# Reordering the opening, the boundary between the halves and the end of attention in a fused attention and expert kernel

## What was changed

The opening takes its loads in another order (tokens first, then pieces, the first query weights and half of the mask), the first query weights land in `k_rot` and `v_tok` instead of `raw`, the first two mask parts in `soft` and `prob_t`, and the last two in `raw` later. GpSimd splits the key and value weights and VectorE the first query weights. K0, Q0a and Q0b are projected ahead of V0; the values of tick 0, the first two tiles of group 1, the last two mask parts and the last two context pieces move into tick 0. In ticks of pair 0, `add_output` of tile 0 stands ahead of `add_rotated` of the first unit. At the boundary `turn_trig` stands later in the tick, with the token tiles it delayed between the output projections. At the end the gates' softmax, the statistics of group 6 and the second bottleneck product stand behind the last attention matmuls or later, and the next to last expansion is cut in two around the last turn. Blank lines, two hunks and most unchanged lines are left out.

```diff
@@ -39,7 +39,7 @@
 SEQ = ["Q0a", "Q0b", "K0", "V0", "Q1a", "Q1b", "Q2a", "Q2b", "K1", "V1", "Q3a", "Q3b"]
-OPENING = ["K0", "V0", "Q0a", "Q0b"] + SEQ[4:]
+OPENING = ["K0", "Q0a", "Q0b", "V0"] + SEQ[4:]
@@ -221,14 +221,17 @@
...
-        piece_raw = [[raw[:, 1, :], raw[:, 2, :], k_rot_v, v_tok_v]] + [
+        piece_raw = [[raw[:, 1, :], raw[:, 2, :], raw[:, 1, :], raw[:, 2, :]]] + [
...
-        mask_raw = [o.bitcast(I32) for o in (q_rot[:, 0, :], q_rot[:, 1, :], soft_v, prob_t_v)]
+        mask_raw = [o.bitcast(I32) for o in (soft_v, prob_t_v, raw[:, 0, 0:GROUP], raw[:, 0, GROUP:2 * GROUP])]
+        first_wq = [k_rot_v, v_tok_v]
         trig_place = [[straight_v, raw[:, 0, :]], [raw[:, 2, :], raw[:, 2, :]]]
-        trig_ps = [[(y_ps[0], y_ps[1]), (soft_ps, proj_ps[2])], [(attn_ps[0], attn_ps[1])] * 2]
+        trig_ps = [[(y_ps[0], y_ps[1])] * 2, [(attn_ps[0], attn_ps[1])] * 2]
@@ -343,27 +346,39 @@
...
             sp.dma_start(pos_i[:, :], pos).then_inc(pos_landed, 16)
+            def load_mask(part):
+                for r in range(2):
+                    sp.dma_start(mask_raw[part][r * S:(r + 1) * S, :], mask[:, part * GROUP:(part + 1) * GROUP]
+                                 ).then_inc(mask_landed[part], 16)
+            def load_tokens(group):
+                for i in range(2 * group, 2 * group + 2):
+                    sp.dma_start(resid[:, 2 * i:2 * i + 2, :], x[:, 2 * i:2 * i + 2, :]).then_inc(x_landed[group], 16)
+            def load_first_wq(pair):
+                sp.dma_start(first_wq[pair], wq[pair * P:(pair + 1) * P, :]).then_inc(wq_landed[pair], 16)
+            load_tokens(0)
...
             load_piece(0, 1)
-            for i in range(2):
-                sp.dma_start(resid[:, 2 * i:2 * i + 2, :], x[:, 2 * i:2 * i + 2, :]).then_inc(x_landed[0], 16)
+            load_first_wq(0)
+            load_mask(0)
+            load_tokens(1)
+            load_first_wq(1)
+            load_mask(1)
+            sp.wait_ge(piece_lo_ready, 1)
             load_piece(0, 2)
+            sp.wait_ge(piece_lo_ready, 2)
             load_piece(0, 3)
-            sp.wait_ge(piece_lo_ready, 1)
-            load_wq(0, 0)
-            for i in range(2, 4):
-                sp.dma_start(resid[:, 2 * i:2 * i + 2, :], x[:, 2 * i:2 * i + 2, :]).then_inc(x_landed[1], 16)
-            sp.wait_ge(piece_lo_ready, 2)
-            load_wq(1, 0)
-            for part, place_ in enumerate(mask_raw):
-                for r in range(2):
-                    sp.dma_start(place_[r * S:(r + 1) * S, :], mask[:, part * GROUP:(part + 1) * GROUP]
-                                 ).then_inc(mask_landed[part], 16)
             sp.wait_ge(trig_turned, GROUPS)
+            for part in range(GROUPS, HALVES * GROUPS):
+                load_mask(part)
+            sp.wait_ge(bias_ready, HALVES * GROUPS)
             load_wo(0, 0)
-            sp.wait_ge(wq_lo_ready[0], 1)
+            sp.wait_ge(piece_lo_ready, 3)
...
             sp.dma_start(resid[:, TILES:2 * TILES, :], x[:, TILES:2 * TILES, :]).then_inc(x_rest_landed, 16)
+            sp.wait_ge(piece_lo_ready, PIECES)
@@ -435,8 +453,12 @@
...
                         wq_part(1, it + 2)
+                    if start and s == 0:
+                        piece_part(0, 2)
...
                         times_sin(name, owner)
+                    if start and s == 0:
+                        piece_part(0, 3)
@@ -462,21 +484,21 @@
...
             gather(0, 0)
+            wkv_part(1)
+            inverse_root(0)
...
             times_sin("K0", 0, opening=True)
-            inverse_root(0)
-            wq_part(0, 1)
+            weights_lo(flat3(wq_lo[:, 1]), first_wq[1], flat3(wq_hi[:, 1]), wq_hi_ready[1], wq_lo_ready[1], 1)
             times_sin("Q0a", 0, opening=True)
+            times_sin("Q0b", 0, opening=True)
             inverse_root(1)
-            wq_part(1, 1)
-            times_sin("Q0b", 0, opening=True)
...
                 if half == 1:
-                    pool.wait_ge(trig_ready, 8)
-                iteration(half * KVH, moments_of=half + 1)
+                    pool.wait_ge(trig_ready, 6)
+                iteration(half * KVH, moments_of=half + 1, start=half == 0)
@@ -588,12 +610,20 @@
...
                         wq_part(1, it + 2)
-                    if closing and s == 2 and not ending:
-                        fill_tables(h, 0)
-                    if first and half == 1 and s == 0:
-                        fill_tables(1, 1)
+                    if first and half == 0 and s == 0:
+                        turned_hi(1, 0)
+                        turned_hi(1, 1)
+                        piece_part(0, 2)
+                        piece_part(0, 3)
...
                         swap(units[1], owner)
+                    tables = None
+                    if closing and s == 2 and not ending:
+                        tables = 0
+                    if first and half == 1 and s == 0:
+                        tables = 1
+                    if tables is not None:
+                        fill_tables(1, tables)
@@ -606,17 +636,21 @@
...
                         swap(units[2], owner)
+                    turning = None
                     if closing and s >= 1:
-                        j, t = 2 * h + s // 3, 2 if s == 2 else 0
-                        turned_hi(j, t)
-                        turned_hi(j, t + 1)
+                        turning = 2 * h + s // 3, 2 if s == 2 else 0
                     if first and s == 0:
-                        turned_hi(2 * half + 1, 2)
-                        turned_hi(2 * half + 1, 3)
+                        turning = 2 * half + 1, 2
+                    if turning and tables is None:
+                        turned_hi(turning[0], turning[1])
+                        turned_hi(turning[0], turning[1] + 1)
...
                     nc.scalar.copy(prob_t[:, :], soft_ps[:, :]).then_inc(probs_copied, 1)
+                    if tables is not None:
+                        turned_hi(turning[0], turning[1])
+                        turned_hi(turning[0], turning[1] + 1)
@@ -639,22 +673,18 @@
...
             piece_part(0, 1)
+            turned_hi(0, 0)
+            turned_hi(0, 1)
+            weights_hi(flat3(wq_hi[:, 0]), first_wq[0], wq_landed[0], wq_hi_ready[0], 1)
+            turned_hi(0, 2)
+            turned_hi(0, 3)
...
             swap("K0", 0, opening=True)
-            piece_part(0, 2)
-            piece_part(0, 3)
+            weights_hi(flat3(wq_hi[:, 1]), first_wq[1], wq_landed[1], wq_hi_ready[1], 1)
+            swap("Q0a", 0, opening=True)
+            swap("Q0b", 0, opening=True)
+            fill_tables(0, 1)
             lift_values("V0", 0, opening=True)
-            turned_hi(0, 0)
-            turned_hi(0, 1)
-            wq_part(0, 1)
-            turned_hi(0, 2)
-            turned_hi(0, 3)
-            fill_tables(0, 1)
-            swap("Q0a", 0, opening=True)
-            wq_part(1, 1)
-            swap("Q0b", 0, opening=True)
-            turned_hi(1, 0)
-            turned_hi(1, 1)
@@ -878,20 +908,26 @@
...
                                             ALU.mult).then_inc(probs_done, 1)
-                    if pair == 0 and not (start and s == 0):
+                    if start and s == 0:
+                        token_lo(1, 0)
+                        token_lo(1, 1)
+                        normalise(1, 2)
+                        normalise(1, 3)
+                    if pair == 0:
...
                         times_cos(units[0], owner)
-                        add_rotated(units[0], owner)
...
                     if not last:
+                        add_rotated(units[0], owner)
...
                         add_rotated(units[1], owner)
-                    if turning:
+                    tables = closing and s == 2 and not ending or first and half == 1 and s == 0
+                    if turning and not tables:
@@ -899,7 +935,14 @@
...
                         add_output(done_half, done_it, done_g, 2)
+                        if tables:
+                            token_lo(turning[0], turning[1])
+                            token_lo(turning[0], turning[1] + 1)
                         add_output(done_half, done_it, done_g, 3)
+                    if start and s == 0:
+                        for part in range(GROUPS, HALVES * GROUPS):
+                            make_bias(part)
+                        dve.wait_ge(bias_ready, HALVES * GROUPS)
@@ -909,10 +952,6 @@
...
                         gates_top(0)
-                        group_stats(6)
-                        moments(6)
-                        gates_softmax(0)
-                        gate_bottleneck(0)
@@ -922,45 +961,38 @@
...
             nc.vector.tensor_scalar(pos_u[:, :], pos_f[:, :], 0.0, float(MAX_POS - 1), ALU.max, ALU.min).then_inc(pos_step, 1)
-            dve.wait_ge(wkv_hi_ready, 1)
-            nc.vector.tensor_tensor(flat(wkv_lo), raw[:, 0, :], flat(wkv_hi).bitcast(F32),
-                                    ALU.subtract).then_inc(wkv_lo_ready, 1)
```

(158 more changed lines are left out.)

## The computation

```python
def reference(x, ctx, pos, mask, g_xattn, g_ffn, Wq, Wk, Wv, Wo, A_w, B_w, Wq_w, keys):
    # x, ctx: 32 x 64 x 512 float32; 32 query heads, 8 key/value heads, head size 128
    def attention(query, key, Wq, Wk, Wv, Wo):
        q = heads(query @ Wq); k = heads(key @ Wk); v = heads(key @ Wv)
        q = q * cos[pos] + rotate_half(q) * sin[pos]
        k = k * cos[pos] + rotate_half(k) * sin[pos]
        k, v = repeat(k, 4), repeat(v, 4)
        scores = where(mask == 0, -1e9, q @ k.T / sqrt(128))
        return merge(softmax(scores) @ v) @ Wo
    def ffn(x):
        top_vals, top_idx = top_k((x @ Wq_w.T) @ keys.T, 16)      # of 64 experts
        gate = scatter(softmax(top_vals), top_idx)
        z = (x @ A_w.T).reshape(..., 64, 8) * gate[..., None]
        return z.reshape(..., 512) @ B_w.T * 2
    x = x + tanh(g_xattn) * attention(layernorm(x), ctx, Wq, Wk, Wv, Wo)
    return x + tanh(g_ffn) * ffn(layernorm(x))
```

## The kernel as it stood

| | before |
|---|---|
| median of 3 runs (lowest, highest) | 1278.08 us (1274.88, 1278.37) |
| profiled execution: its time, its span | 1277.89 us, 1276.1 us |
| PE busy; DVE; ACT; POOL | 1222.3 us (96%); 911.0 (71%); 484.0 (38%); 503.7 (39%) |
| PE busy in 10 to 16, 16 to 22, 22 to 32, 32 to 45, 45 to 60 us | 5.77, 2.58, 5.32, 8.17, 11.14 us |
| granted clock in the same stretches | 1.00, 1.00, 0.66, 0.84, 0.80 |
| PE busy in 600 to 620 us, granted clock | 17.41 us, 0.91 |
| PE busy in 1140 to 1160 us, granted clock | 14.21 us, 0.83 |
| last attention matmuls of tick 0 (59.47 us) waited before for x_lo | 3.37 us |

### Profiler output for the unedited kernel

How to read it: one execution, slowest core, us unless ns; L and a number is a source line. 1 busy time by engine, 2 the same in 40 slices (tenths; PEclk the granted TensorE clock), 3 DMA queues, 4 the chain that set the end, 5 groups by cost and what they waited for, 6 DMA issues and landing times.

```text
span 1276.1 us, 21692 instructions
## 1 busy us (share of the span) xinstructions
PE 1222.3 (96%) x7984; PEld 999.2 (78%) x7984; DVE 911.0 (71%) x1330; ACT 484.0 (38%) x767; POOL 503.7 (39%) x277
## 2 busy tenths in 40 slices
PE   4799999999999999989999999999999999998998
PEld 3578888888888888877878888888888888876876
DVE  6687867767676767787677767676867677885663
ACT  4343434343444434344343334343434343431110
POOL 4263534434443424375353524353535344520000
PEclk8899999999999999989999999999999999998999
DMA  7210110101010101122110101010101111100001
GB/s 252 114 63 21 34 50 33 49 33 49 31 52 16 62 3 66 34 73 89 38 51 17 51 16 66 16 66 16 50 32 33 49 33 49 43 17 17 33 34 50
DMA packets 19355, 60.69 MB, mean 48 GB/s; under 512 B 2545, under 2 KB 2673, under 8 KB 19185
## 3 DMA queue, kind: packets, MB, share of 16 engines
q1 hardware_dynamic: 18080, 57.43, 13.1%
q0 software_dynamic: 768, 2.10, 0.5%
q10 hardware_dynamic: 464, 0.60, 0.1%
HBM read 55.92 MB, written 4.19 MB: 47 GB/s over the span
## 4 chain that ended last, share of the span: by engine, by line
PE 87%; DVE 5%; issue 3%; POOL 2%; ACT 1%; DMA 0%; DVEq 0%; ACTq 0%
PE proj_ps L1012 15%; PE proj_ps L1014 14%; PE proj_ps L1013 14%; PE y_ps L1012 10%; PE y_ps L1014 10%; PE y_ps L1013 10%; PE soft_ps L1192 5%; PE attn_ps L1255 5%; PE soft_ps L1234 2%; POOL swapped L418 1%; PE soft_ps L1087 1%; DVE q_rot L763 1%; PE attn_ps L1025 1%; DVE resid L775 1%; DVE stats L696 1%
## 5 line engine op out<-in xcount | busy, mean ns | idle before, releaser
L418 POOL TENSOR_TENSOR swapped<-swapped,sin_t 128x512 f32<-128x512 f32 x160 | 269.6, 1685 | 605.6 <-ACT swapped L550 598.2
L763 DVE TENSOR_TENSOR q_rot<-straight,swapped 128x512 f32<-128x512 f32 x128 | 206.7, 1615 | 45.1 <-DVE straight L747 32.2
L1012 PE MATMUL y_ps<-wo_hi,o_hi 128*128 128x512 f32 x512 | 204.2, 399 | 14.1 <-DVE resid L775 8.3
L1012 PE MATMUL proj_ps<-x_hi,wq_hi 128*128 128x512 f32 x512 | 212.9, 416 | 1.2 <-ACT sin_t L531 1.2
L1014 PE MATMUL proj_ps<-x_hi,wq_lo 128*128 128x512 f32 x512 | 202.8, 396 | 0.0
L1013 PE MATMUL proj_ps<-x_lo,wq_hi 128*128 128x512 f32 x512 | 201.6, 394 | 0.0
L1013 PE MATMUL y_ps<-wo_lo,o_hi 128*128 128x512 f32 x512 | 201.0, 393 | 0.0
L1014 PE MATMUL y_ps<-wo_hi,o_lo 128*128 128x512 f32 x512 | 200.8, 392 | 0.0
L631 ACT CAST o_hi<-attn_ps 128x512 fp32r<-128x512 f32 x128 | 68.8, 589 | 303.1 <-PE attn_ps L1255 303.1
L775 DVE SCALAR_TENSOR_TENSOR resid<-y_ps,gate_gain,resid 128x512 f32<-128x512 f32 x128 | 95.5, 746 | 108.8 <-PE y_ps L1014 108.4
L549 ACT COPY swapped<-proj_ps 64x512 f32<-64x512 f32 x160 | 93.5, 584 | 128.1 <-PE proj_ps L1014 81.8
(11 more groups left out here) (127 smaller groups left out, 1918.3 us busy)
## 6 DMA issues: line engine op xcount, KB each, us to landing
raw<-wq_dram SPq DMA_DIRECT2D x32, 512.0 KB, 3.3
raw<-wo_dram SPq DMA_DIRECT2D x32, 512.0 KB, 3.5
raw<-wkv_dram SPq DMA_DIRECT2D x15, 512.0 KB, 3.2
out_dram<-q_rot SPq DMA_DIRECT2D x16, 256.0 KB, 2.0
raw<-ctx_t_dram SPq DMA_DIRECT2D x6, 512.0 KB, 4.3
resid<-x_dram SPq DMA_DIRECT2D x4, 512.0 KB, 9.0
resid<-x_dram SPq DMA_DIRECT2D x1, 2048.0 KB, 9.7
raw<-a_t_dram SPq DMA_DIRECT2D x2, 512.0 KB, 3.7
```

The lines of the kernel that those rows point to most:

```text
L418: nc.gpsimd.tensor_tensor(swapped[:, u % 2, :], swapped[:, u % 2, :], sin_t[:, g * GROUP:(g + 1) * GROUP], ALU.mult).then_inc(sin_done, 1)
L763: nc.vector.tensor_tensor(dst, straight[:, r % 2, :], swapped[:, u % 2, :], ALU.add).then_inc(rope_done, 1)
L1012: nc.tensor.matmul(ps, l_hi, r_hi, start=begin and i == 0, stop=False)
```

## Expected

The prediction took TensorE, busy for 96% of the span, to bound the kernel. Opening 11, boundary 3 and end 9 sum to 23 us gained, less a little for new waits: 1257 us, range 1247 to 1268.

## Measured

| | before | after |
|---|---|---|
| median (lowest, highest) | 1277.63 us (1274.88, 1278.37), 4 runs | 1247.50 us (1245.66, 1247.98), 4 runs |
| profiled execution: time, span | 1277.89, 1276.1 us | 1247.37, 1245.6 us |
| PE busy | 1222.3 us | 1211.3 us |

A forecast was written before the change was run, and what follows sets the result against it.

The forecast's parts named there:

- TensorE bounds the kernel, only its idle time can be won: Whole kernel: TensorE is busy for 96% of the span, nearly everything else hides behind it; only idle time can be won.
- Output tile added earlier: Adding the first output tile earlier moves VectorE work that waits for TensorE anyhow; counted as nothing.
- The strongest way to slower: Pair-0 ticks: first addition holds VectorE, delaying rotations and scores; 0.75 us in 32 ticks, near 1283 us; slower 0.04.
- Opening: 11 us: Kernel start: tokens load first, so the first scores start near 34.5 instead of 45.49 us; 11 us gained.
- The first half of the sum: Opening: wkv_lo about 2.34 us on GpSimd, K0 four us later, V0 until about 31, scores near 34.5.
- The hold of Q0b's rotation by the statistics of group 1: Opening: Q0b's rotation, held by GpSimd and group 1's statistics, lets the scores start near 34.5 us.
- the present 3.4 us wait for x_lo: Tick 0: about 3 us of added VectorE work would mostly replace this existing wait; 11 us kept.
- Boundary: 3 us: Between the halves: table turns leave the 2.8 us o_lo wait and some ten slow matmuls; 4 us, 3 counted.
- End: 9 us: End of attention: 5.8 us o_lo wait, about 2 us of half-clock matmuls, most of 1.4 us o_hi wait go.

## Review

### Why the prediction was right in its range and wrong in its parts

The forecast was 1257 us, 1247 to 1268, by 23 us gained less a little; measured were 1247.5 us and 30.1 us. Two large misses cancelled in part: the order of additions, counted at nothing, gave 12.8 us in the third ticks, and the opening fell 9 us short of its term. Even so the measured time is only 0.5 us inside the range. That the number held is luck.

**The main cause of the gain is VectorE's order: work that TensorE waits for no longer stands behind work that it does not wait for.** With only the addition of the first output tile put back behind the rotation, the kernel took 1261.95 us instead of 1247.5 us; with only that order changed in the old kernel it took 1267.03 us instead of 1277.04 us. That is 10.0 to 14.5 us of the 30.1. With only statistics and gates put back ahead of the low parts at the end of attention it took 1254.64 us, 7.1 us more. Together the two are 17 to 22 us.

- *TensorE bounds the kernel, only its idle time can be won.* Right, with an addition: half-clock time counts as well. Of 30.5 us between the spans, 19.5 us are idle time and 11.0 us are busy time.
- *Output tile added earlier: nothing to gain, VectorE waits for TensorE there anyhow.* This is the step that failed most. It holds in the first tick of an iteration (16.99 us before, 16.98 after). In the third tick GpSimd splits the query weights, 2.40 us, beside the rotation, which then takes 2.82 instead of 0.69 us; the addition behind it came late, and TensorE lost 0.65 us in each plain iteration and 3.2 us beside the statistics of iteration 8 (1.6 us of these when only the order was undone in the new kernel). The profile before showed it: 8.3 us of waits for `resid` in 14 pieces, and rotations of 1615 ns in the mean, where one alone takes 0.69 us. I took the order of one tick for the order of all.
- *The strongest way to slower: the first addition holds VectorE until TensorE is through, 0.75 us in each of 32 ticks.* It did not come: apart from tick 0 of the opening, which has no output to add, no tick became longer by more than 0.05 us. (The sum for it was also off: 1257 us and 24 us are 1281 us, not 1283 us.)
- *Opening: 11 us.* It gave 1.8 us in the pair of profiles. The first half of the sum was fair: wkv_lo on GpSimd 2.35 us (estimate 2.34), K0 6.5 instead of four us later than before, V0 projected by about 32 us, scores at 37.65 us (forecast 34.5). The hold of Q0b's rotation by the statistics of group 1 was foreseen but sized too small; with them behind it the scores start at 34.28 us. The step that failed is that the work moved into tick 0 would mostly take the place of the present 3.4 us wait for x_lo and cost nothing. Instead that wait grew to 5.3 us, and tick 0, between exponentials, went from 14.18 to 20.24 us. The size of the work was fair: split, normalisations and values take 1.29, 1.00 and 0.68 us unstretched, 3.0 us together, and VectorE waited 3.3 us for ScalarE's and GpSimd's parts of the rotations in the old tick 0. Two costs were left out. The two context pieces went to GpSimd, whose splits of 2.48 and 2.34 us stretched two of VectorE's normalisations from 1.00 to 3.04 us and a rotation from 0.69 to 2.75 us, 4.1 us on the chain that ends in x_lo. And behind the longer wait TensorE ran the last attention matmuls and the next scores at half clock (granted 0.57 instead of 1.00), 1.8 us. With those splits made by VectorE at the end of tick 0 instead, the kernel took 1242.51 us and tick 1 began 3.5 us earlier. Starting the scores 3.4 us earlier by itself brought tick 1 forward by only 0.6 us.
- *Boundary: 3 us.* 5.9 us, of which 0.7 to 1.6 us belong to the order of additions (0.7 went with it in the new kernel, 1.6 came with it in the old one), and 2.1 us to the closing tick of the first half (24.41 to 22.32 us; 3.4 us in the executions in which the new tick ran at full clock, 21.05 us). There a wait of 3.4 us of the first table turn for its gathered rows is gone, which the forecast did not have. The boundary's part was not run by itself; it is read from the tick times.
- *End: 9 us.* Right: 10.1 us. With VectorE's order alone undone the stretch from the last exponential to the end is 7.5 us longer (7.1 us by the medians), against 7.8 us counted for the wait for o_lo and the half-clock matmuls behind it. The other 2.6 us, TensorE's filling product and the split last expansion, were not taken apart; the 1.4 us wait for o_hi is gone with them.

How much of the total the opening gave is uncertain by about 5 us: the unchanged old opening took 63.93 us to tick 1 in one profile and 68.61 us in another, because TensorE ran a projection (2.5 us) and then tick 0 (2.2 us) once near full clock and once mostly at half clock. The three profiles with the new opening unaltered gave 62.16, 62.81 and 62.22 us. So the new opening may also have made that time more even; three profiles are too few to tell.

### What to carry to other kernels

Read every tick of a loop, not one of them: an order that is idle in one tick can cost TensorE in the next, where GpSimd works beside VectorE. In an in-order engine put first what the bounding engine waits for, and behind it what may be stretched. Moving work from an idle opening into the first loop body gains only if the engine that takes it has slack there, and if what moves with it to another engine does not stretch it; look at which wait ends last in that body, and start times of one recurring instruction are a cheap measure of it.

### What the runs showed of the hardware

- A GpSimd subtraction over 128x1024 in SBUF (2.3 to 2.5 us) holds some VectorE operations between SBUF places until it ends: an addition of two inputs takes 0.69 us alone and 2.8 us beside it, a pair of normalisations with one input 1.00 and 3.04 us. Beside the same subtractions VectorE's multiplications and copies out of PSUM stay at 0.68 us, and a maximum over 128x512 in SBUF stays at 0.69 us. The Trainium skill, GPSIMD Engine Reference, section Specifications, lists this contention for instructions in a two-port mode or with two SBUF inputs; the trace agrees for the additions, and in which mode the normalisations ran no run here shows.
- The clock in a thin stretch differs between executions that reach it in the same way: granted 0.97 in one profile and 0.55 in another over the same 8 us of an unchanged opening, which are the levels of 2.4 and 1.2 GHz mixed, worth 2.5 us there and 4.7 us by tick 1. The closing tick of the first half shows it again: after 1.35 and 0.63 us of waiting, TensorE's output products ran partly at half clock in two profiles (22.3 us, granted 0.92) and at full clock in three with the same program there (21.04 to 21.06 us, granted 1.00). So a difference of 1 to 5 us between two profiles can be the clock alone. The Trainium skill, TensorE: Matmul & The Clock Gate, section What's actually happening, says that the number of slow matmuls at a kernel's start varies from run to run; here the variation is seen 30 and 560 us into the span.
